# Attention heads: both fp16 halves of the row maxima on VectorE, the turn ahead of the next scores, the quotients in two steps

### What is the reference?

```python
def _L0_attn_ref(x, w_qkv, w_out, q_norm_w, k_norm_w):
    # H = 16, D = 32, T = 512
    q = _rmsnorm(_rope(q), q_norm_w)
    k = _rmsnorm(_rope(k), k_norm_w)
    attn = jnp.einsum('bqhd,bkhd->bhqk', q, k) * scale
    causal = jnp.tril(jnp.ones((T, T), dtype=bool))
    attn = jnp.where(causal[None, None], attn, -jnp.inf)
    attn = jax.nn.softmax(attn, axis=-1)
    out = jnp.einsum('bhqk,bkhd->bqhd', attn, v).reshape(B, T, C)
    return out @ w_out.T
```

### What does the change do?

VectorE now makes both halves of the maxima (`high_m`, `low_m`), and GpSimd's `set_m` is gone. VectorE's division of a pair of heads is split: the reciprocal stands between the two halves of the maxima, the multiplications behind them. TensorE turns the maxima of h+1 directly behind the transposed scores of h, in front of the plain scores of h+2. At the start VectorE copies the turned maxima of head 0 only ahead of the last maximum of head 1.

```diff
@@ -604,24 +604,11 @@
                     pool.wait_ge(pv_mm, h - 1)
                 pool.tensor_tensor(p_lo[h % 2][:, a:b], e32[h % 2][:, a:b], p_hi[h % 2][:, a:b], ALU.subtract).then_inc(p_low_rest, 1)
 
-            def set_m(h):
-                nm = aw[:, 96 + 4 * (h % 2):100 + 4 * (h % 2)]
-                pool.wait_ge(s_max, 4 * h + 4)
-                pool.tensor_scalar(qm32[:, h % 2], nm, 1 / S_MAX, None, ALU.mult).then_inc(m_step, 1)
-                pool.wait_ge(m_step, 2 * h + 1)
-                pool.tensor_copy(qm[:, h % 4, :, 0], qm32[:, h % 2]).then_inc(m_step, 1)
-                pool.wait_ge(m_step, 2 * h + 2)
-                pool.tensor_tensor(qm[:, h % 4, :, 1], qm32[:, h % 2], qm[:, h % 4, :, 0], ALU.subtract).then_inc(m_set, 1)
-
             def att_rest(g):
                 pool.wait_ge(att_high, g + 1)
                 pool.tensor_tensor(att16[:, g, :, 1], att32[g % 2], att16[:, g, :, 0], ALU.subtract).then_inc(att_low, 1)
 
-            set_m(0)
-            set_m(1)
             for h in range(H):
-                if h + 2 < H:
-                    set_m(h + 2)
                 low_p(h)
                 if h >= 7 and h % 4 == 3:
                     att_rest((h - 7) // 4)
@@ -1283,10 +1270,18 @@
                 i = S_ROWS[k]
                 b, at = S_AT[i]
                 dve.wait_ge(s_mm, 4 * h + (1, 3, 3, 4)[k])
-                if h >= 2:
-                    dve.wait_ge(m_set, h - 1)
                 dve.tensor_reduce(aw[:, 96 + 4 * (h % 2) + i:97 + 4 * (h % 2) + i], S_BANK[b][:, at:at + (i + 1) * P], AX.X,
                                   ALU.max, negate=True).then_inc(s_max, 1)
+
+            def high_m(h):
+                dve.wait_ge(s_max, 4 * h + 4)
+                dve.tensor_scalar(qm[:, h % 4, :, 0], aw[:, 96 + 4 * (h % 2):100 + 4 * (h % 2)], 1 / S_MAX, None, ALU.mult)\
+                    .then_inc(m_high, 1)
+
+            def low_m(h):
+                dve.wait_ge(m_high, h + 1)
+                dve.scalar_tensor_tensor(qm[:, h % 4, :, 1], aw[:, 96 + 4 * (h % 2):100 + 4 * (h % 2)], 1 / S_MAX,
+                                         qm[:, h % 4, :, 0], ALU.mult, ALU.subtract).then_inc(m_set, 1)
 
             def keep_m(h):
                 dve.wait_ge(m_turned, h + 1)
@@ -1300,11 +1295,16 @@
                     dve.wait_ge(pv_mm, h - 1)
                 dve.tensor_tensor(p_lo[h % 2][:, a:b], e32[h % 2][:, a:b], p_hi[h % 2][:, a:b], ALU.subtract).then_inc(p_low_first, 1)
 
-            def normal(pair):
+            def invert(pair):
                 src = PV_BANK[pair % 2][:, 0:8 * VW].rearrange("p (h i d) -> p h i d", h=2, i=TT)
                 r = aw[:, 104 + 8 * (pair % 2):112 + 8 * (pair % 2)]
                 dve.wait_ge(pv_mm, 2 * pair + 2)
-                step(dve.reciprocal(r.rearrange("p (h i) -> p h i", h=2), src[:, :, :, HD]))
+                dve.reciprocal(r.rearrange("p (h i) -> p h i", h=2), src[:, :, :, HD]).then_inc(att_rsum, 1)
+
+            def divide(pair):
+                src = PV_BANK[pair % 2][:, 0:8 * VW].rearrange("p (h i d) -> p h i d", h=2, i=TT)
+                r = aw[:, 104 + 8 * (pair % 2):112 + 8 * (pair % 2)]
+                dve.wait_ge(att_rsum, pair + 1)
                 for k in range(2):
                     at = (2 * (pair % 2) + k) * HD
                     dve.tensor_tensor(att32[pair // 2 % 2][:, :, at:at + HD], src[:, k, :, 0:HD],
@@ -1316,10 +1316,13 @@
 
             for h in range(2):
                 for k in range(4):
+                    if h == 1 and k == 3:
+                        keep_m(0)
                     s_maximum(h, k)
-                if h == 0:
-                    keep_m(0)
-            low_v(TT - 1)
+                high_m(h)
+                if h == 1:
+                    low_v(TT - 1)
+                low_m(h)
             for h in range(H):
                 if h + 1 < H:
                     keep_m(h + 1)
@@ -1327,11 +1330,17 @@
                 if h + 2 < H:
                     for k in range(4):
                         s_maximum(h + 2, k)
-                if 3 <= h < H - 1 and h % 2 == 1:
-                    normal((h - 3) // 2)
-                if h == H - 2:
-                    normal(H // 2 - 2)
-            normal(H // 2 - 1)
+                    high_m(h + 2)
+                pair = (h - 3) // 2 if h < H - 2 else H // 2 - 2
+                ends = h == H - 2 or (3 <= h < H - 2 and h % 2 == 1)
+                if ends:
+                    invert(pair)
+                if h + 2 < H:
+                    low_m(h + 2)
+                if ends:
+                    divide(pair)
+            invert(H // 2 - 1)
+            divide(H // 2 - 1)
             att_rest(HG - 1)
 
             def attention_tile_stats(i):
@@ -1736,11 +1745,11 @@
                     pe.wait_ge(v_high_set, TT - 1)
                     pe.wait_ge(v_low_set, TT - 1)
                 st_product(h)
+                if h + 1 < H:
+                    turn_m(h + 1)
                 if h + 2 < H:
                     for k in range(3):
                         s_product(h + 2, k)
-                if h + 1 < H:
-                    turn_m(h + 1)
                 if h >= 1:
                     pv(h - 1)
                 if h + 2 < H:
```

More of the change, by code:

```diff
@@ L281, in slot_kernel @@
         mask_set = sem("mask_set")
-        m_step, last_att_low = sem("m_step"), sem("last_att_low")
+        att_rsum = sem("att_rsum")
+        m_high, last_att_low = sem("m_high"), sem("last_att_low")
         junk = sb("junk", [P, D], F16)
@@ L290, in slot_kernel @@
         gb = sb("gb", [P, 3 * C])
-        qm32 = st[:, 32:40].rearrange("p (s i) -> p s i", s=2)
         qk_rot = sem("qk_rot")
```

### Where does the old version spend its time?

How to read it: one execution, slowest core, us unless ns; L and a number is a source line. 1 busy time by engine, 2 the same in 40 slices (tenths; PEclk the granted TensorE clock), 3 DMA queues, 4 the chain that set the end, 5 groups by cost and what they waited for, 6 DMA issues and landing times.

```text
span 1531.4 us, 23893 instructions
## 1 busy us (share of the span) xinstructions
PE 1485.2 (97%) x7382; PEld 690.1 (45%) x7382; DVE 876.9 (57%) x1866; ACT 594.3 (39%) x1129; POOL 156.1 (10%) x296
## 2 busy tenths in 40 slices
PE   9999999999999999999999999999999999887799
PEld 5444444444444444444444444444444444445443
DVE  2487887777535555554555356666665563666543
ACT  1845454444222444443232123444433321467431
POOL 0111111111000000000000000000000020444400
PEclk9999999999999999999999999999999999998999
DMA  8266666655334333321112323333321212000100
GB/s 317 78 184 184 190 190 169 153 155 148 113 96 97 110 96 98 108 89 55 48 49 75 103 76 96 102 103 96 103 89 52 92 42 76 1 1 9 22 1 28
DMA packets 150320, 149.13 MB, mean 97 GB/s; under 512 B 87680, under 2 KB 87936, under 8 KB 150272
## 3 DMA queue, kind: packets, MB, share of 16 engines
q1 hardware_dynamic: 150000, 147.46, 33.4%
q0 software_dynamic: 272, 1.05, 0.2%
HBM read 105.48 MB, written 25.17 MB: 85 GB/s over the span
## 4 chain that ended last, share of the span: by engine, by line
PE 84%; DVE 7%; ACT 3%; POOL 2%; issue 2%; DMA 0%; DVEq 0%; POOLq 0%; ACTq 0%
PE banks L1415 83%; DVE aw L1288 1%; POOL ea L588 1%; POOL ea L605 1%; ACT qu L634 0%; PE banks L1649 0%; DVE ea L1080 0%; DVE ea L1169 0%; DVE pn L920 0%; ACT ea L670 0%; PE banks L1685 0%; PE banks L1418 0%; ACT ea L664 0%; DVE rb L1052 0%; ACT pn L658 0%
## 5 line engine op out<-in xcount | busy, mean ns | idle before, releaser
L1415 PE MATMUL banks<-qu,pt 128*128 128x512 f16 x2304 | 529.4, 379 | 5.9 <-DVE qu L1071 3.4
L1415 PE MATMUL banks<-ah,pn 128*128 128x512 f16 x2304 | 528.8, 379 | 2.4 <-DVE ah L1100 2.3
L1415 PEld LDWEIGHTS banks<-qu,pt 128*128 128x128 f16 x2304 | 224.6, 98 | 280.4 <-DVE ea L1080 5.4
L1415 PEld LDWEIGHTS banks<-ah,pn 128*128 (+1 forms) x2304 | 223.2, 98 | 280.2 <-issue 14.9
L714 ACT ACTIVATE ea<-banks,st 128x512 f32<-128x512 f32 x192 | 149.2, 777 | 506.9 <-DVE st L1090 506.9
L1100 DVE SCALAR_TENSOR_TENSOR ah<-ea,st,ah 128x512 f16<-128x512 f32 x192 | 144.3, 752 | 151.6 <-ACT ah L719 151.6
L1088 DVE TENSOR_REDUCE st<-banks 128x1 f32<-128x512 f32 x192 | 132.6, 691 | 109.5 <-PE banks L1415 109.5
L719 ACT ACTIVATE ah<-ea,st 128x512 f16<-128x512 f32 x192 | 138.6, 722 | 81.6 <-DVE st L1098 81.6
L1415 PE MATMUL banks<-pn 128*128 128x512 f16 (+1 forms) x608 | 163.3, 425 | 2.2 <-DVE pn L920 1.0
L1103 DVE SCALAR_TENSOR_TENSOR acc<-ea,st,acc 128x512 f32<-128x512 f32 x192 | 143.2, 746 | 0.0
L1415 PE MATMUL banks<-hs,wr 128*128 128x512 f16 x576 | 129.2, 379 | 0.2
(11 more groups left out here) (235 smaller groups left out, 1078.2 us busy)
## 6 DMA issues: line engine op xcount, KB each, us to landing
pt<-pt_scratch SPq DMA_DIRECT2D x128, 256.0 KB, 2.6
wr<-weight_units SPq DMA_DIRECT2D x84, 256.0 KB, 2.6
cx<-in_ctx SPq DMA_DIRECT2D x64, 256.0 KB, 2.9
pt_scratch<-pt SPq DMA_DIRECT2D x64, 256.0 KB, 2.9
weight_units<-wr SPq DMA_DIRECT2D x28, 256.0 KB, 2.9
cx<-in_wqkv_t SPq DMA_DIRECT2D x24, 256.0 KB, 2.7
cx<-in_w_t SPq DMA_DIRECT2D x24, 256.0 KB, 2.7
cx<-in_w SPq DMA_DIRECT2D x24, 256.0 KB, 2.7
```

The costliest lines, as they stand in the source:

```text
L1415: return pe.matmul(o, w, r, start=start, stop=stop, **kw)
```

### What were the times without the change?

| what | value |
|---|---|
| time, median of three | 1533.22 us (1532.66 to 1534.22) |
| profiled execution, its time and span | 1533.24 us, 1531.4 us |
| TensorE busy over the span | 1485.2 us (97%) |
| VectorE, ScalarE, GpSimd busy over the span | 876.9, 594.3, 156.1 us |
| stretch 1366 to 1432 us (steady state of the heads): TensorE, VectorE, ScalarE, GpSimd busy | 48.81, 45.59, 43.80, 31.94 us of 66 |
| granted TensorE clock in that stretch, share of full speed | 0.80 |

### What was predicted before the run?

A loop of waits through GpSimd's queue was taken to bound the heads' stage; VectorE at 4.2 us a head would follow. 0.55 us over 14 heads (7.7) plus 0.5 at the start: 1533.2 less 8.2 is 1525 us, range 1519.5 to 1530.5.

### Did it help?

Faster: a run takes 0.75% less time than it did.

The kernel after takes 1522.07 us (median, 1520.86 to 1522.47), beside 1533.72 us for the kernel before in the same comparison: a ratio of 0.9925 with an interval of 0.9912 to 0.9937, or 11.6 us less. 8.2 us less were forecast.

The account below looks back on a forecast made before the run.

Parts of the forecast that it names:

- Step 1: Heads' stage: the product waits for GpSimd's low half, queued behind three small steps (0.79 us with gaps); two heads in 9.8 us.
- Step 2: Heads' stage after the change: VectorE's work plus the turn's way there and back takes over as bound, 4.2 us a head.
- Step 3: VectorE's sum per head: copy 0.43, low half near 0.96, maxima 1.70, small steps 0.2 each, reciprocal 0.1, transposes and handoffs 0.6.
- Step 4: Base 4.75 us a head, 0.55 saved over 14 heads (7.7 us); start about 0.5 us more saved, ScalarE-bound tail unchanged.
- The fear for the other side: Turn ahead of the three scores: at 1.2 GHz turn and TensorE's work in series, 4.9 us a head, 1536 us; no separate chance.

### Why the direction was right and the size too small

**The main cause.** The maxima's halves left GpSimd for VectorE, and that cut two pieces out of a loop between the two engines. With six idle matmuls in front of each product, which held the clock at full speed, the kernel before takes 4.72 us a head: maxima 1.70, small steps on GpSimd until the turn 0.92, the turn and its copy 0.89, a gap of 0.03, and VectorE's low half of the exponentials 1.18, which is held up until 0.55 us after the end of GpSimd's own, and that one stands right behind the small steps. After the change the turn starts 0.47 instead of 0.92 us behind the maxima (0.45 less), and VectorE's low half takes 0.69 instead of 1.18 us (0.49 less), since GpSimd's now runs under the maxima, which aren't slowed by it. That makes 3.78 us a head, and nine of the fourteen heads measured 3.78 to 3.85. The share of the hold-up was shown by a run: with the three small steps still on GpSimd, only the turn ahead of the scores and GpSimd's low half made over half its columns, the head fell from 4.72 to 4.24 us in most heads. Where only GpSimd's queue was swapped, its low half ahead of the small steps, VectorE's low half was held up for as much as 2.14 us and nothing was gained (1535.4 us against 1534.2). The share of the shorter way, 0.45 us, is read from the traces; no run shortened that way alone.

**Step 1, the loop that the forecast named: a real one, but not the only one.** It said that the product with the values waits for GpSimd's low half, which waits behind the small steps, and that this sets the pace. That loop stands in the trace of before: the chain that ended last goes over the product in every second head or so, and in these heads TensorE runs at 1.2 GHz for a while. The granted clock there, for three stretches of 5 us in a row:

```profile
1380.00:1385.00 5.00, 3.14 (x63) 2.42 (x64) 4.17 (x10) 3.38 (x5) 2.21 (x4) 1.00 0.00 0
```

```profile
1385.00:1390.00 5.00, 4.59 (x70) 3.21 (x67) 2.75 (x7) 3.21 (x4) 2.21 (x4) 0.66 0.02 5
```

```profile
1390.00:1395.00 5.00, 2.93 (x54) 2.00 (x49) 4.14 (x11) 3.73 (x5) 2.21 (x4) 1.00 0.00 0
```

After a wait of 1.27 us in front of a product and 46 matmuls partly at 1.2 GHz, the turn, which stands behind the scores, comes late. TensorE before, the first matmul of the product and two of 512 columns:

```profile
1384.68 0.18 PE L1415 MATMUL banks<-pn,h 128*128 128x33 f16 x1 [1.27 <-POOL ea L605]
...
1385.75 0.63 PE L1415 MATMUL banks<-cx,pn 128*128 128x512 f16 x1
...
1390.27 0.38 PE L1415 MATMUL banks<-cx,pn 128*128 128x512 f16 x1
```

With the wait filled by idle matmuls the clock was 1.00 and the program 3.8 us faster; with only the turn put ahead of the scores it was 3.5 us faster at a clock of 0.87. Either takes away that loop, and the loop of the main cause, just below it, keeps the pace at 4.72 us instead of 4.86. That is about 2.1 us of the 3.5 and 3.8; the rest of these two differences lies outside the heads or in the spread of the kernel before (1532.0 to 1535.6 us), and no run says which. The Trainium skill, page "TensorE: Matmul & The Clock Gate", section "HAM oscillation — how this bites in real kernels", describes a loop in which each burst of matmuls starts at half clock again after the wait ahead of it. The traces agree in part: the clock was 0.80 with the waits and 1.00 with them filled, but the burst shown here began at full speed behind its wait (0.18 us a matmul) and fell to half speed about 1 us into it.

**Step 2, what takes over: right in kind.** VectorE's queue with the turn's way there and back was named as the next bound, and the trace after shows just that: about 0.03 us between the long instructions and one wait of 0.49 us.

**Step 3, the sum of 4.2 us a head: too large by one term.** VectorE's low half was put in with its mean of before, 0.96 us. That mean is a mixture, mainly of 0.69 and 1.18, and what 1.18 has above 0.69 is a hold-up by GpSimd, not work. VectorE before, then GpSimd:

```profile
1383.90 1.18 DVE L1301 TENSOR_TENSOR h<-pn,h 128x512 f16<-128x512 f32 x1
...
1389.44 0.69 DVE L1301 TENSOR_TENSOR ea<-qu,h 128x512 f16<-128x512 f32 x1
```

```profile
1382.89 1.64 POOL L605 TENSOR_TENSOR ea<-qu,h 128x768 f16<-128x768 f32 x1
...
1387.61 1.64 POOL L605 TENSOR_TENSOR h<-pn,h 128x768 f16<-128x768 f32 x1
```

The first pair overlaps, and VectorE's ends 0.55 us after GpSimd's; in the second GpSimd's has ended at 1389.25. In the kernel after, VectorE's low half took 0.69 us in every head. The rest was near: small steps 0.18 each (0.2 forecast), turn and handoffs 0.6. Without the hold-up in it the sum would have been 3.9; measured are 3.81 in the mean of the nine undisturbed heads and 4.04 over all fourteen. The Trainium skill, page "SBUF — State Buffer", section "Who interferes with whom", has the rule: a VectorE instruction with two inputs in SBUF blocks against a GpSimd one that reads SBUF, while a reduction doesn't. The trace agrees: up to 2.14 us against 0.69 for the subtraction with two SBUF inputs, 1.69 us for the four maxima whether GpSimd runs or not.

**Step 4, the base and the ends.** The head before was taken as 4.75 us, from first to last turn with the quick start in it; in steady state it is 4.86. At the start 0.5 us less was forecast and 0.5 us more measured. The second head's maxima do begin 0.56 us sooner after the first head's (2.97 instead of 3.53 us), but the last maximum of head 1 has to wait for its scores, which share a bank with the turned maxima of head 0 and so come only after the copy, and the low half of the last values (0.68 us) now stands between the two halves of the maxima. VectorE after:

```profile
1363.55 0.43 DVE L1288 COPY cx<-banks 32x512 f16<-32x512 f16 x1
1364.49 0.42 DVE L1273 TENSOR_REDUCE aw<-banks 128x1 f32<-128x256 f32 x1 [0.51 <-PE banks L1424]
1364.95 0.18 DVE L1278 TENSOR_SCALAR junk<-aw 128x4 f16<-128x4 f32 x1
1365.03 0.68 DVE L1252 SCALAR_TENSOR_TENSOR hs<-banks,pn 128x512 f16<-128x512 f32 x1
1365.63 0.17 DVE L1283 SCALAR_TENSOR_TENSOR junk<-aw,junk 128x4 f16<-128x4 f32 x1
```

The end was forecast to stay and became 0.8 us shorter. In the traces the last head's exponentials begin 1.13 us behind the last copy instead of 2.25, as ScalarE is further along by then, and from there to the last low half it is 0.3 us more; no run takes that apart. So of the forecast's two ends one missed by 1.0 us and the other by 0.8, the opposite way, and that they nearly cancel is luck.

**The fear for the other side did not come true.** The forecast's strongest way to a slower time was the turn in front of the scores with TensorE at half clock, 4.9 us a head and 1536 us (by its own 4.75 us and 14 heads the sum is 1535.3). The clock rose to 0.94, and with the turn put back behind the scores the changed kernel took 1523.7 us, ratio 0.9930 to the one before against 0.9925, with intervals that overlap (0.9914 to 0.9947, 0.9912 to 0.9937): the order has no weight there that could be told. Nor has the split of the quotients (1523.2 us without it, ratio 0.9931, but four executions from 1520.7 to 1525.5). In the kernel before, the order alone gave 3.5 us. So of the change's parts, the place where the maxima's halves are made carries most of the gain; it was not run with both other parts undone, and the new order at the start was not varied.

**The account.** Per head, 4.86 to 4.72 by the loss of the half-clock loop (0.14), 4.72 to 3.81 by the shorter way and the missing hold-up (0.91), and 3.81 to 4.04 given back (0.23), nearly all by new hold-ups: 0.81 us before rounding, over 14 heads 11.4 us; start and end together add 0.3.

### What carries over to other kernels?

A mean duration that mixes two values is a question, not a price: look at the single instructions, and at what the other engine did when the long ones ran. Where VectorE and GpSimd both work on SBUF, it paid here to place GpSimd's long instructions under VectorE's reductions from PSUM; a queue order on GpSimd that started its instruction earlier, but beside a two-input one of VectorE, gained nothing (1535.4 us against 1534.2). And after a loop is found, ask which is the next below it: here the second was 0.14 us a head under the first, so removing the first alone was worth 3.5 to 3.8 of the 11.6 us.

### What did the runs show of the hardware?

The hold-up reaches very small instructions and goes both ways. In the kernel after, the low half of four maxima, normally 0.18 us, takes 1.08 us beside a GpSimd instruction, and right after it GpSimd's low half of the exponentials takes 2.08 instead of 1.64 us, begun while VectorE's of 0.69 us was running. VectorE, then GpSimd:

```profile
1396.47 1.08 DVE L1283 SCALAR_TENSOR_TENSOR junk<-aw,junk 128x4 f16<-128x4 f32 x1
...
1398.50 0.69 DVE L1296 TENSOR_TENSOR h<-pn,h 128x512 f16<-128x512 f32 x1
```

```profile
1396.37 1.15 POOL L609 TENSOR_TENSOR pn<-pn 128x512 f16<-128x512 f32 x1
1398.61 2.08 POOL L605 TENSOR_TENSOR h<-pn,h 128x768 f16<-128x768 f32 x1 [1.09 <-issue]
```

VectorE's ends at 1397.55, 0.03 us after GpSimd's at 1397.52. The other hold-ups in the 14 heads are 0.60, 1.08 and 1.03 us instead of 0.18; with this one 3.1 us together, nearly all of the 0.23 us a head that were given back. Two of them, 0.60 and 1.03 us, fall on the high half of the maxima, which reads a single tensor, so not only instructions with two inputs in SBUF were held up. The 512-column subtraction ends 0.55 us after GpSimd's instruction, less than its own 0.69.
